# Decoder block on eight cores: another order in the head and at the loop's end, and a last stage by token tile

### Which function is being tuned?

```python
x = x + L0_attn(layernorm(x))                 # 16 heads of 8, 32 sequences of 64 tokens
x = x + L0_xattn(layernorm(x), ctx_1024)      # cross attention, 4 key/value heads
x = x + L0_ffn(layernorm(x))                  # router: top 2 of 8 experts, plus a shared one
x = x + L1_attn(layernorm(x))                 # causal attention
x = x + L1_xattn(layernorm(x), ctx_1024)      # softmax at a temperature from a small network
x = x + L1_ffn(layernorm(x))                  # the last stage, below

def L0_ffn(x):
    scores = sigmoid(xf @ gate_w.T + lb_bias)
    topw, topi = top_k(scores, 2)
    # the weight of each expert is a mean over all tokens that chose it
    wmean = (topw * m).sum() / max(cnt, 1)

def L1_ffn(x):
    h = bit_linear(x, w1)            # x rounded to 8 bits per token, w1 to -1, 0, 1
    h = silu(depthwise_conv1d(h))    # 512 channels, 3 taps along the sequence
    return bit_linear(h, w2)         # h rounded per token, back to 128 channels
```

### Which lines change?

It has three parts. In the head the weights of the first attention are loaded ahead of the second pair of tiles; projections, statistics and factors of items 1 to 5 take other places in the order of each engine; a run of 16 `keep_clock` matmuls stands between the projection of item 0 and the tokens of item 1, and other runs change in length. At the loop's end the last score blocks, value products and output projections stand ahead of the expert products 1 to 4, and the choice of experts is cut at other tiles. In the last stage each of the core's two token tiles goes by itself from the attention's heads through residual, normalisation, rounding and transposition to the convolution; the second tile's convolution is cut in two halves of 256 channels, and the three passes that round and clip the hidden values become two, without the type bfloat16 before the transposition. The scalar engine is reordered to match. The core of the diff:

```diff
-CHOSEN_TILES = (0, 2, TILES - 6, TILES - 4, TILES)
+CHOSEN_TILES = (0, 2, 8, 12, 16)
...
-                                               bc(rsum[:, t, :], 2, DH), ALU.mult)
-            last.then_inc(a.s.nans.sem, 1)
-            dve.wait_ge(a.s.nans.sem, a.s.nans.at(2))
-
-            nc.vector.memset(carrier[:], 0.0)
-            nc.vector.copy_predicated(heads[:].rearrange("p t (h d) -> p t h d", h=H), bc(isnan[:], 3, DH),
-                                      zeros[:].rearrange("p t (h d) -> p t h d", h=H)).then_inc(a.s.heads.sem, 1)
+                nc.vector.tensor_tensor(heads[:, t, :].rearrange("p (h d) -> p h d", h=H), O[:, t, :, 0:DH],
+                                        bc(rsum[:, t, :], 2, DH), ALU.mult).then_inc(a.s.nans.sem, 1)
+                dve.wait_ge(a.s.nans.sem, a.s.nans.at(t + 2))
+
+                nc.vector.memset(carrier[:], 0.0)
+                nc.vector.copy_predicated(heads[:, t, :].rearrange("p (h d) -> p h d", h=H), bc(isnan[:, t, :], 2, DH),
+                                          zeros[:, t, :].rearrange("p (h d) -> p h d", h=H)).then_inc(a.s.heads.sem, 1)
+
...
+        def dve_residual_tile(dve, a, t):
+
+            if t == 0:
+                dve.wait_ge(a.s.plus.sem, a.s.plus.at(1))
+            dve.wait_ge(a.s.out_ps.sem, a.s.out_ps.at(t + 1))
+            nc.vector.tensor_tensor(x[:, t, :], outbanks[t][:, TOK:TOK + D], x[:, t, :], ALU.add).then_inc(a.s.res.sem, 1)
+
+        def dve_tile_stats(dve, a, n, t):
+
+            dve.wait_ge(a.s.res.sem, a.s.res.at(t + 1))
+            nc.vector.bn_stats(stats[:, t, :], x[:, t, :]).then_inc(n.stats.sem, 1)
+            dve.wait_ge(n.stats.sem, n.stats.at(t + 1))
+            nc.vector.bn_aggr(mv[:, t, :], stats[:, t, :]).then_inc(n.aggr.sem, 1)
+            dve.wait_ge(n.aggr.sem, n.aggr.at(t + 1))
+            nc.vector.tensor_scalar(vareps[:, t, :], mv[:, t, 1:2], EPS, None, ALU.add).then_inc(n.vareps.sem, 1)
+
+        def pool_tile_rstd(pool, n, t):
+
+            pool.wait_ge(n.vareps.sem, n.vareps.at(t + 1))
+            nc.gpsimd.tensor_tensor(rstd[:, t, :], vareps[:, t, :], minus_half[:, t, :], ALU.pow).then_inc(n.rstd.sem, 1)
 
...
         slots = [psK, psQ, psT[1]]
+        TAPS = (1, 0, 2)
+        convbanks = ((psS[0], 0, HID), (psS[1], 0, HID // 2), (psT[0], HID // 2, HID))
+        tokenbanks = (psK, psT[1])
+        hiddenTbanks = (psQ, psK, psT[1])
...
+        def dve_quantise(dve, t):
+
+            one = slice(t, t + 1)
+            n = [5 * t]
+
+            def then(ins):
+                n[0] += 1
+                ins.then_inc(f.xstep.sem, 1)
                 dve.wait_ge(f.xstep.sem, f.xstep.at(n[0]))
 
-            dve.wait_ge(fn.normed.sem, fn.normed.at(2))
-            then(nc.vector.tensor_reduce(amax[:], xn[:], AX.X, ALU.max, apply_absolute_value=True))
-            then(nc.vector.tensor_scalar(amax[:], amax[:], 1e-5, 1.0 / 127.0, ALU.max, ALU.mult))
-            then(nc.vector.reciprocal(ainv[:], amax[:]))
-            then(*[nc.vector.tensor_scalar(xi[:, t, :], xn[:, t, :], ainv[:, t:t + 1], ROUND, ALU.mult, ALU.add) for t in range(2)])
-            then(nc.vector.tensor_scalar(xi[:], xi[:], ROUND + 127.0, ROUND - 128.0, ALU.min, ALU.max))
-            for t in range(2):
-                nc.vector.tensor_scalar(xi[:, t, :], xi[:, t, :], ROUND, amax[:, t:t + 1], ALU.subtract, ALU.mult).then_inc(f.xq.sem, 1)
-
...
+        def pe_conv(pe, t, part):
+
+            to, lo, hi = convbanks[part]
+
+            for n, k in enumerate(TAPS):
+                if lo == 0:
+                    pe.wait_ge(f.xs.sem, f.xs.at(3 * t + n + 1))
+                last = nc.tensor.matmul(to[:, 0:hi - lo], xs[:, k, t * P:(t + 1) * P], taps[:, k, lo:hi], start=False, stop=(n == 2))
             last.then_inc(f.h_ps.sem, 1)
...
+        def dve_hidden_scale(dve, t):
+
+            m = hmax[:, t:t + 1]
+            dve.wait_ge(f.hstep.sem, f.hstep.at(2 * t + 1))
+            nc.vector.reciprocal(hinv[:, t:t + 1], m).then_inc(f.hstep.sem, 1)
             nc.vector.tensor_scalar(outstep[:, t:t + 1], m, wmean[:, 1:2], None, ALU.mult).then_inc(f.outstep.sem, 1)
-            dve.wait_ge(f.hstep.sem, f.hstep.at(3 * n))
-            wait(dve, f.hi, n - 2)
-            nc.vector.tensor_scalar(hr[:, t, :], hs[:, t, :], r, ROUND, ALU.mult, ALU.add).then_inc(f.hr.sem, 1)
+            dve.wait_ge(f.hstep.sem, f.hstep.at(2 * t + 2))
...
+        def dve_convolved_hidden(dve):
+
+            half = HID // 2
+            dve_hidden_largest(dve, 0, 0, HID, hmax[:, 0:1], 1)
+            nc.vector.tensor_scalar(hmax[:, 0:1], hmax[:, 0:1], 1e-5, 1.0 / 127.0, ALU.max, ALU.mult).then_inc(f.hstep.sem, 1)
+            dve_hidden_scale(dve, 0)
+            dve_hidden_round(dve, 0, 0, HID, 1)
+            dve_hidden_largest(dve, 1, 0, half, halfmax[:, 0:1], 2)
+            nc.vector.tensor_scalar(halfmax[:, 0:1], halfmax[:, 0:1], 1e-5, 1.0 / 127.0, ALU.max, ALU.mult).then_inc(f.hhalf.sem, 1)
+            dve_hidden_clip(dve, 0, 0, HID)
+            dve_hidden_largest(dve, 1, half, HID, halfmax[:, 1:2], 3)
+            dve.wait_ge(f.hhalf.sem, f.hhalf.at(1))
+            nc.vector.tensor_scalar(hmax[:, 1:2], halfmax[:, 1:2], 1.0 / 127.0, halfmax[:, 0:1], ALU.mult, ALU.max).then_inc(f.hstep.sem, 1)
+            dve_hidden_scale(dve, 1)
+            dve_hidden_round(dve, 1, 0, half, 2)
+            dve_hidden_clip(dve, 1, 0, half)
+            dve_hidden_round(dve, 1, half, HID, 3)
+            dve_hidden_clip(dve, 1, half, HID)
...
+        def act_hiddenT(act, t, lo, hi, n):
+
             act.wait_ge(f.hT_ps.sem, f.hT_ps.at(n))
-            wait(act, f.out_ps, n - 2)
-            nc.scalar.activation(hT[:, t, :], psTb[t][:, 0:HC * P], ACT.Copy).then_inc(f.hT.sem, 1)
+            nc.scalar.activation(hT[:, t, lo:hi], hiddenTbanks[n - 1][:, lo:hi], ACT.Copy, bias=-ROUND).then_inc(f.hT.sem, 1)
...
+            keep_clock(pe, 6)
             pe_tokens_transposed(pe, a)
+            keep_clock(pe, 5, psO)
             pe.wait_ge(a.s.xT.sem, a.s.xT.at(1))
...
                 pe_values(pe, E2, g)
             keep_clock(pe, 8)
-            pe_headsT(pe, E2)
-            keep_clock(pe, 3)
-            pe_out(pe, E2)
+            pe_headsT_tile(pe, E2, 0)
+            keep_clock(pe, 2)
+            pe_headsT_tile(pe, E2, 1)
+            pe_out_tile(pe, E2, 0)
+            keep_clock(pe, 1)
+            pe_out_tile(pe, E2, 1)
...
-                pe_conv_bias(pe, t)
-            keep_clock(pe, 6)
-
+            pe_conv_bias(pe)
+            keep_clock(pe, 4)
             pe.wait_ge(fn.normed.sem, fn.normed.at(1))
-            keep_clock(pe, 4)
-            for step in (1, 3, 5):
+            keep_clock(pe, 3)
+            for step in (1, 3):
                 pe.wait_ge(f.xstep.sem, f.xstep.at(step))
                 keep_clock(pe, 3)
-            pe_tokens(pe)
+            pe.wait_ge(f.xstep.sem, f.xstep.at(5))
+            keep_clock(pe, 2)
+            pe_tokens(pe, 0)
             keep_clock(pe, 3, psO)
+            pe_conv(pe, 0, 0)
+            pe_tokens(pe, 1)
+            keep_clock(pe, 3, psO)
+            pe_conv(pe, 1, 1)
+            pe_conv(pe, 1, 2)
+            pe_hiddenT(pe, 0, range(HC), 1)
+            keep_clock(pe, 4, psO)
+            pe_hiddenT(pe, 1, range(HC // 2), 2)
+            pe_hiddenT(pe, 1, range(HC // 2, HC), 3)
+            pe_second(pe, 0, range(HC), 1)
+            pe_second(pe, 1, range(HC // 2), 2)
+            pe_second(pe, 1, range(HC // 2, HC), 3)
+
...
             last = ITEMS - 1
             pipe_max_copy(dve, last)
+            dve_choose(dve, 1)
+            pipe_residual(dve, last - 2)
+            pipe_heads(dve, last - 1)
+            pipe_route_stats(dve, last - 2)
             pipe_logits(dve, last - 3)
-            pipe_residual(dve, last - 2)
-            pipe_route_stats(dve, last - 2)
-            dve_choose(dve, 1)
-            pipe_heads(dve, last - 1)
-            pipe_logits(dve, last - 2)
-            dve_choose(dve, 2)
             pipe_heads(dve, last)
             pipe_residual(dve, last - 1)
+            pipe_logits(dve, last - 2)
+            pipe_residual(dve, last)
             pipe_route_stats(dve, last - 1)
             dve_hidden(dve, (0,))
-            pipe_residual(dve, last)
+            pipe_logits(dve, last - 1)
             pipe_route_stats(dve, last)
+            dve_choose(dve, 2)
             dve_hidden(dve, (1,))
-            pipe_logits(dve, last - 1)
             pipe_logits(dve, last)
...
-                wait(pe, t.qk, 2 * k)
+                wait(pe, t.qk, 2 * k if k > 2 else 2)
...
             pipe_block(pe, ITEMS, 0)
             pipe_values(pe, last - 1, 0)
-            pe_choices(pe)
             pipe_headsT(pe, last - 2)
             pipe_route_tokens(pe, last - 3)
+            pe_choices(pe)
+            pipe_block(pe, ITEMS, 1)
             pipe_out(pe, last - 2)
+            pipe_values(pe, last - 1, 1)
+            pipe_block(pe, ITEMS + 1, 0)
```

(141 more changed lines are left out.)

101 lines of the change are left out of this document (52 added, 49 removed).

### What did one profiled run look like?

One profiled execution on the slowest core, in us unless ns is written; L12 is line 12 of the kernel. 1 busy time (PEld: TensorE's weight loads), 2 busy tenths in 40 slices (PEclk: granted clock), 3 DMA queues, 4 the chain that ended last, 5 costly groups with the idle time before them and its releaser, 6 DMA issues.

```text
span 239.7 us, 8674 instructions; the slowest of 8 cores (232.2 to 239.7 us)
## 1 busy us (share of the span) xinstructions
PE 216.6 (90%) x3653; PEld 164.0 (68%) x3653; DVE 149.5 (62%) x430; ACT 134.5 (56%) x273; POOL 110.0 (46%) x143
## 2 busy tenths in 40 slices
PE   8979959999999999999998999989799898888882
PEld 5756636878878877787877766778577666666431
DVE  5554723437877777676678855685677238964553
ACT  3577164458788887596556435464456328570241
POOL 7377277267888877973865410110730024220100
PEclk9999775579999999999999999999999999999996
DMA  5911110212222332213121000000000000000000
GB/s 87 331 46 38 37 36 16 63 24 57 76 81 78 84 85 57 74 44 83 43 57 38 24 3 3 0 4 0 5 0 3 0 3 0 3 0 0 3 0 22
DMA packets 5510, 9.63 MB, mean 40 GB/s; under 512 B 608, under 2 KB 4832, under 8 KB 5472
## 3 DMA queue, kind: packets, MB, share of 16 engines
q1 hardware_dynamic: 5472, 9.08, 13.8%
HBM read 8.95 MB, written 0.13 MB: 38 GB/s over the span
## 4 chain that ended last, share of the span: by engine, by line
PE 68%; DVE 12%; ACT 9%; issue 8%; POOL 2%; POOLq 0%; ACTq 0%; DVEq 0%
PE psO L1738 12%; PE psS L1670 8%; PE psT L1687 6%; PE psK L1643 4%; PE psT L1680 4%; PE psO L340 3%; PE psK L1646 3%; PE psS L1028 2%; PE psV L1657 2%; PE psK L340 2%; PE psS L603 2%; PE psV L1761 2%; PE psK L1621 2%; DVE maxes L1458 1%; PE psK L588 1%
## 5 line engine op out<-in xcount | busy, mean ns | idle before, releaser
L1458 DVE TENSOR_REDUCE maxes<-psS 128x16 f32<-128x1024 f32 x31 | 37.8, 1218 | 26.2 <-PE psS L1670 26.1
L1670 PE MATMUL psS<-kx,qT 32*64 32x256 f32 x496 | 37.9, 417 | 0.3 <-issue 0.3
L1687 PE MATMUL psT<-qx,kT 32*64 32x256 f32 x512 | 37.3, 407 | 0.0
L1968 POOL TENSOR_TENSOR kx<-kT,w_A 128x1024 f32<-128x1024 f32 x14 | 26.5, 1892 | 15.9 <-ACT kT L1871 14.6
L1988 POOL TENSOR_TENSOR qx<-qT,w_A 128x1024 f32<-128x1024 f32 x16 | 30.5, 1905 | 0.9 <-PE psT L1687 0.9
L1881 ACT ACTIVATE probs<-psT 128x1024 f32<-128x1024 f32 x16 | 16.4, 1025 | 15.2 <-PE psT L1687 15.2
L1881 ACT ACTIVATE shifted<-psT 128x1024 f32<-128x1024 f32 x16 | 16.4, 1025 | 12.4 <-PE psT L1687 12.4
L1738 PEld LDWEIGHTS psO<-vbd,shifted 128*64 128x64 f32 x512 | 17.8, 148 | 6.5 <-issue 6.5
L1670 PEld LDWEIGHTS psS<-kx,qT 32*64 32x64 f32 x496 | 19.6, 140 | 1.7 <-issue 1.2
L1738 PEld LDWEIGHTS psO<-vbd,probs 128*64 128x64 f32 x512 | 16.3, 138 | 6.3 <-issue 6.1
L340 PE MATMUL psK<-ones 128*128 128x256 bf16 x126 | 17.1, 274 | 3.2 <-DVE esums L736 1.7
(11 more groups left out here) (364 smaller groups left out, 473.0 us busy)
## 6 DMA issues: line engine op xcount, KB each, us to landing
w_D<-weights_D SPq DMA_DIRECT2D x9, 237.0 KB, 2.7
w_F<-weights_F SPq DMA_DIRECT2D x6, 219.5 KB, 2.5
context<-ctx_T SPq DMA_DIRECT2D x2, 512.0 KB, 8.7
w_C<-weights_C SPq DMA_DIRECT2D x4, 209.5 KB, 2.4
x<-x_tiles SPq DMA_DIRECT2D x1, 640.0 KB, 7.6
w_E<-weights_E SPq DMA_DIRECT2D x3, 159.5 KB, 2.1
w_D<-weights_D SPq DMA_DIRECT2D x2, 237.5 KB, 2.6
w_C<-weights_C SPq DMA_DIRECT2D x2, 209.0 KB, 2.5
```

What stands on the lines that cost most here:

```text
L1458: nc.vector.tensor_reduce(maxes[:, k % 2, 2 * half:2 * half + 2, 0:2 * HG], scores[:, :].rearrange("p (g r m) -> p g r m", g=2, m=S), AX.X ...
L1670: last = nc.tensor.matmul(banks[g % 2][o:o + 64, n * 256:n * 256 + 256], qT4[rows_of(g), k % 4, batch(b)], kx2[rows_of(g), k % 2, :, batch ...
L1687: last = nc.tensor.matmul(psT[g % 2][64 * e:64 * e + 64, n * 256:n * 256 + 256], kT4[rows_of(g), k % 4, batch(2 * e + n)], qx2[rows_of(g), ...
L1968: nc.gpsimd.tensor_tensor(kx2[:, k % 2, :, :], bc(kT4[:, k % 4, :], 1, HG), bc(w("headmask"), 2, TOK), ALU.mult).then_inc(t.kx.sem, 1)
```

### How long did it take before?

| what | value |
|---|---|
| time, median of 3 executions | 240.8 us (240.08 to 241.17) |
| time of the profiled execution | 241.47 us |
| span of the slowest core in it | 239.7 us (the cores: 232.2 to 239.7) |
| busy: PE, DVE, ACT, GpSimd | 216.6, 149.5, 134.5, 110.0 us |
| chain that ended last: PE, DVE, ACT, issue | 68%, 12%, 9%, 8% of the span |
| granted TensorE clock, core mean | 0.947 to 0.997 of full speed |
| L1028, convolution, psS<-taps,xs | 12 matmuls, 5.42 us |

### What happened to the run time?

New time over old: 0.9648, so faster.

The changed kernel takes 234.05 us (233.11 to 234.53, median of 4 executions) where the kernel before takes 240.99 us in the same comparison. The ratio is 0.9648, with a 95% interval of 0.9595 to 0.9702.

A forecast was written before the change was run, and what follows sets the result against it. The slowest core's clock was taken to decide: 232.2 + 1 - 4.5 = 229 us if all held, 240.8 - 4.5 = 236.3 us without help from the head. About 4 us returning there gave 232.5 us, range 228.0 to 238.0 us.

The forecast's parts named there:

- The granted clock in the head is the largest part: Head, 30 to 120 us: the clock's fall becomes rarer or shorter, returning about 4 of 7.5 us between cores 5 and 7.
- two helpers: Head: projections and a run of 16 keep_clock matmuls put where PE waited ahead of the stretch where core 7 lost its clock.
- The loop's end saves 1.5 us: Loop's end: three of five expert products no longer precede the last heads and run during the router's choices, saving 1.5 us.
- The slower way that the prediction named: New order opens a hole elsewhere; a further 7 us lost at the slowest core, near 243 us; slower by over 0.5%: 0.07.
- The last stage saves 3 us: Last stage, serial chain: convolution begins some 2 us sooner, halved passes and a dropped pass save about 1 us; 3 us together.
- the 5.43 us of convolution, which stay: Last stage: the convolutions were taken to keep their 5.43 us, only beginning some 2 us sooner.
- A small term: Whole kernel: 1 us added to the slowest core's 232.2 us span when reckoning the time with all clocks held.

### Why the prediction came out right, and by which wrong steps

The kernel became faster by 3.5% in the ratio, inside the forecast range (228 to 238 us, point 232.5 us against 234.05 us measured). The main cause is the head, the part that fills the pipeline. It saves 10.9 us up to the last query mask of GpSimd, the end of the steady loop, on the slowest core (129.61 to 118.69 us), and with the new head alone the kernel took 232.29 us against 243.29 us. Against that the new order of the loop's end costs 5.2 us; with it put back as it was, head and last stage kept, the kernel took 228.95 us, a ratio to the kernel before of 0.9419 in place of 0.9648. That the sum came near is partly luck.

- **The granted clock in the head is the largest part: right in kind, too small.** The prediction let about 4 of the 7.5 us between a core that kept its clock and the slowest come back. In the head all came back: the slowest core used to reach the last query mask 7.1 us behind one that kept its clock (129.61 and 122.50 us), the clock between 27 and 49 us went from 0.59 to 1.00, and in the profiled execution no core of the changed kernel is below 1.00 before 136 us. The prediction named two helpers, the new places of the projections and a run of 16 `keep_clock` matmuls. Without that run seven of eight cores fell at 11 to 19 us and the last query mask came 2.3 us later in the mean, but none fell between 19 and 49 us, where the kernel before fell: the long fall is kept away by the order. The Trainium skill, page "TensorE: Matmul & The Clock Gate", Part 1, says that activity releases the clock and holes in PE's work bring it down. The head agrees: with the 16 `keep_clock` matmuls taken out, a hole with 0.04 us of PE work in 3 us is followed by 7 us with a mean clock of 0.54 on one of the cores.
- **The head's order as a gain of its own: missed.** The sum had no term for it, and this is the largest gain that it lacks. On cores that kept their clock before and after, the last query mask comes at 122.5 us and at 116.6 to 118.7 us, 5.1 us earlier in the mean. (On the slowest cores it is 3.8 us, which with the 7.1 us of clock makes the 10.9 us.) The statistics of item 4 start at 17.8 us in place of 27.9 us, and a wait of 2.16 us on PE and the chain behind it disappear. The prediction compared cores with and without the fall and took the better of them as what a clean head would be; it didn't read the waits that were left on that core.
- **The loop's end saves 1.5 us: wrong, with the sign reversed.** "Three of the five expert products no longer stand ahead of the last heads, and can run while the vector engine works through the router's choices" tells the move rightly (two stood ahead of the transposition of the last heads, one ahead of their projection), but at full clock it changes nothing (31.74 and 31.79 us from the last query mask to the first instruction that sums the experts' weights, with 503 and 506 matmuls recorded in it and PE busy for 29.74 and 30.19 us: the products still stand ahead of that point, and PE has only 2.0 and 1.6 us of idle time to put them in). And it takes wide products out of the stretch behind the last value products. There seven of eight cores fell to 0.50 for up to 14 us, which makes the stretch 36.90 us. With two of the products put back right behind the last value product the falls took a quarter of that or were gone, and the kernel took 231.27 us. With this order put alone on the kernel before, the time rose to 246.57 us against 243.29 us.
- **The slower way that the prediction named was this one.** It said that the new order could open a hole elsewhere and lose the clock there. That happened, for 5.2 us and not for 7, and the head had given enough to pay for it. The slowest core is still 7.3 us behind the fastest (7.5 us before), but this is no fall that moved: with the new head and the old loop's end no core fell there. The lost clock costs 5.1 us of the 7.3 us; the other 2.1 us lie ahead of the last query mask, at full clock (118.69 and 116.59 us).
- **The last stage saves 3 us: the mechanism right, the size 2.6 us** (19.82 to 17.21 us; 2.3 us between cores at 19.50 and 17.21 us). The start of the convolution moved by 2.22 us, the part behind it by 1.13 us, as estimated, but the term "the 5.43 us of convolution, which stay" was mis-sized: they became 6.17 us. Of the 0.74 us, 0.48 us pass between the tiles' products, where the second tile is transposed behind the first tile's convolution and its first shifted copy is written; the rest is in the products. The new last stage and its `keep_clock` matmuls, added to the new head, took the kernel from 232.29 to 228.95 us.

The sum of the prediction, 4 + 1.5 + 3 = 8.5 us, stands against 10.9 - 5.2 + 2.6 = 8.3 us between the two profiled spans, and against 6.9 us between the medians. The three terms are off by 6.9, 6.7 and 0.4 us; the first two nearly cancel, and that is luck. A small term is off too: the prediction added 1 us to go from a span to a time, where it is 1.8 us in the profiled executions of both kernels.

What stays open: which of the properties of the stretch behind the last value product brings the clock down. With two wide products among the value products the fall came later and the time was 233.52 us; with the same two behind the last value product, 231.27 us and falls of a quarter of the length. The old order, which has wide products in both places, holds on all cores. The new order of the vector and scalar engines at the loop's end and the tiles at which the choice is cut were not tried by themselves, nor was the share of the load order in the head's gain.

### What carries over to other kernels?

When the cores of one program differ by a lost clock, read the waits on the core that kept it, not only the distance to it: the order there may be worth as much again. Wide matmuls that fill a serial stretch do two things, they get done and they keep the clock; before they are moved away, look at what is left for PE in that stretch, and compare a core with full clock for the move's own worth. Judge a change of several parts by marks in the timeline on each core, since a gain and a loss of 5 us each don't show in the total.

### What did the runs show of the hardware?

The clock can fall behind a stretch in which PE is hardly ever idle. Windows of core 5 of the changed kernel around the fall, in pieces of a microsecond:

```profile
135.00:136.00 1.00, 1.00 (x17) 0.77 (x18) 0.00 (x0) 0.99 (x3) 0.00 (x0) 1.00 0.00 0
136.00:137.00 1.00, 1.00 (x32) 0.97 (x29) 0.00 (x0) 0.07 (x1) 0.00 (x0) 1.00 0.00 0
137.00:138.00 1.00, 0.50 (x5) 0.44 (x5) 0.60 (x3) 0.00 (x0) 0.00 (x0) 0.88 0.00 0
138.00:139.00 1.00, 0.98 (x4) 0.41 (x5) 0.78 (x3) 0.38 (x1) 0.00 (x0) 0.50 0.00 0
```

From 125 to 137 us PE is recorded as busy all the time, with value products of 18 columns among its work; one hole of half a microsecond follows, and the clock is at 0.50 within that microsecond. That is no rule: core 7 fell almost 3 us behind the start of its hole, and core 2, with the same order, kept 1.00 through two such microseconds:

```profile
135.00:136.00 1.00, 0.50 (x5) 0.37 (x4) 0.67 (x4) 0.00 (x0) 0.00 (x0) 1.00 0.00 0
136.00:137.00 1.00, 0.73 (x8) 0.56 (x6) 0.71 (x2) 0.48 (x2) 0.00 (x0) 1.00 0.00 0
```

The Trainium skill, page "TensorE: Matmul & The Clock Gate", section "HAM oscillation", puts the falls of a kernel that it describes down to waits for DMA that leave PE idle. The trace here does not agree: the only hole in the 12 us ahead of the fall is 0.50 us, where the fall in the head without the run of 16 `keep_clock` matmuls came with a hole of 3 us. What brought this one down is open.

The granted clock took the two values 1.00 and 0.50 and nothing between in every run; 0.88 and 0.81 are means of a window. The same page, Part 1, names these two states of the gate (1.2 and 2.4 GHz), and the traces agree.

A short fall in the causal stage vanished as well. From the first `tally` instruction of the vector engine (the sum of the experts' weights) to `isnan`, where the last stage begins, three of eight cores of the kernel before took 58.1 us and the others 56.5 us. Core 2 of the kernel before, and the same stretch of the changed kernel's core 2:

```profile
155.60:213.70 58.10, 51.49 (x577) 39.95 (x578) 35.41 (x79) 29.83 (x58) 14.43 (x16) 0.97 0.01 1
```

```profile
148.38:204.86 56.48, 51.15 (x588) 39.92 (x589) 35.41 (x79) 30.20 (x61) 14.41 (x16) 1.00 0.01 2
```

With the new head alone and with the new loop's end alone, both without the 11 `keep_clock` matmuls that the change adds at the start of that stage, two and five of the eight cores took 58.2 us; in the five profiles with them (the changed kernel and four variants of it) none took over 57.4 us. That it is these matmuls wasn't tried by itself.
